# More warm-up products at three places of the recurrent attention

## The chip, the cores and the metric

The kernel runs on all 8 cores of one Trainium2 chip. Cores 0 to 3 are one die, 4 to 7 the other. The time of a run is that of its slowest core, in microseconds on the device; a version is measured by the median of several runs. The cores exchange nothing: each computes its own tile of 128 rows of the output, and repeats what it needs of the other rows.

## The reference

Two batches of 512 positions with 128 features pass through a decoder of six blocks, each followed by a residual sum and a layer norm. The change lies in the fourth, a recurrent attention by the delta rule:

```python
def step(S, inp):
    qt, kt, vt, bt = inp
    pred = jnp.einsum('bhk,bhkv->bhv', kt, S)
    vd = bt[..., None] * (vt - pred)
    S = S + kt[..., None] * vd[..., None, :]
    o = jnp.einsum('bhk,bhkv->bhv', qt, S)
    return (S, o)
...
x = _layernorm(x + _L0_attn_ref(x, ...))     # attention over 2 positions
x = _layernorm(x + _L0_xattn_ref(x, ctx, ...))
x = _layernorm(x + _L0_ffn_ref(x, ...))      # 1 shared and 8 routed experts
x = _layernorm(x + _L1_attn_ref(x, ...))     # 4 heads, keys of 32, values of 64; the scan over step
x = _layernorm(x + _L1_xattn_ref(x, ctx, ctx, ...))
x = _layernorm(x + _L1_ffn_ref(x, ...))      # 1 shared and 8 routed experts
```

## The kernel before, in words

The program is written out by hand, one instruction list for each engine: PE (TensorE), DVE (VectorE), ACT (ScalarE), POOL (GpSimd), and SP, which issues the transfers. An engine runs its list in order; what sets the order between engines are waits on semaphores. No planner or pool moves anything.

The recurrent attention works in chunks. The 512 positions of a core are HT = 4 tiles of 128, each of CT = 4 chunks of CH = 32, so NC = 16 chunks in all, with GH = 4 heads of GK = 32 key and GV = 64 value columns. Each chunk is first brought into a form in which it only needs the state S (32 x 64 per head) at its start: the products of `in_chunks` (L1649) give U and W for each chunk, which ACT and DVE copy out of PSUM (`d_u`, `d_w`; DVE's copies are L1244 and L1245, semaphore `d_uw`). Then, on PE:

- the W of the last tile is turned by a transpose (L1670), "the turned W";
- L1675: 64 products of 32x32x32 give the matrices M, by which each chunk passes the state on; ACT and DVE copy them out negated (`d_m`; DVE's is L1248);
- `d_new` (L1684) puts what a chunk adds to the state into its PSUM bank, four products of 32x32x64 a chunk, four chunks ahead of its use; the first four chunks come before step 1;
- the steps n = 1 to 14: four products of 32x32x64 (L1713), one for each head, multiply M by the state; DVE adds the old state (L1257; for n = 0 a copy, L1255) and signals `d_state`, for which PE's next step waits. Beside that PE does `d_new` for a later chunk, or in the last tile (n of 12 and more) `d_against_state` (L1695), sixteen records a step;
- at L1730 the outputs of the last tile follow.

An fp32 product is two matmul records in the trace, each with a weight load.

At 23 places `keep_warm` issues products that nobody reads: a tile `warm` of fp16 zeros times itself, into a bank or a part of one that is free (L1352). The list W at the top of the program says how many at each place:

```python
            def keep_warm(n, bank, w=512, at=0, start=True):

                for _ in range(n):
                    mm(ps[:, bank, at:at + w], warm[:, 0:128], warm[:, 0:w], start=start, stop=True,
                       skip_group_check=not start)
...
            keep_warm(W[17], 7)
            pe.wait_ge(s("d_uw"), 2)
...
            keep_warm(W[18], SB[2], 2 * P, 2 * P, False)
            pe.wait_ge(s("d_m"), 2)
            for n in range(1, NC - 1):
...
                keep_warm(W[9] if n < CT * OT else W[21], SB[(n + 2) % len(SB)], 2 * P, 2 * P, False)
```

OT is 3, so W[9] counts for the steps 1 to 11 and W[21] for 12 to 14. The products of W[17] have 512 columns, those of W[18], W[9] and W[21] have 256.

Of the kernel before, what the change touches and what calls it, by code (L numbers as in the profile page):

```python
# [57 lines left out]
KB = GH * GK + GH  # L58


W = (28, 2, 4, 14, 8, 22, 4, 1, 19, 3, 3, 12, 8, 3, 17, 3, 0, 5, 6, 0, 3, 2, 4, 4, 3)


XS, WS, HS = 2.0 ** 10, 2.0 ** 6, 2.0 ** 4
# [29 lines left out]
def program(nc, a):  # L94
    ctx = ExitStack()
    with ctx:
# [157 lines left out]
        def s(name):  # L254
            if name not in sems:
                sems[name] = sem(name)
            return sems[name]
# [31 lines left out]
        def need(eng, *names):  # L289
            for n in names:  # L290
                if n in LATER_NAMES:

                    eng.wait_ge(s("in_later"), 16 * len(LATER))
                elif n in BEHIND_NAMES:
                    eng.wait_ge(s("in_behind"), 16 * len(BEHIND))
                else:
                    eng.wait_ge(s("in_" + n), 16)
# [1041 lines left out]
        def _(pe):  # L1339
            mm = nc.tensor.matmul  # L1340

            def turn(use, src, tiles=range(HT)):

                for n, t in enumerate(tiles):
                    pe.wait_ge(s("z_ready"), TILES_BEFORE[use] + n + 1)
                    ins = nc.tensor.transpose(ps[:, TURN_BANK[use], 128 * n:128 * n + 128], src[:, t, :], ident[:, :])  # L1346
                ins.then_inc(s("turned"), 1)
# [8 lines that stand above are left out]
            pe.wait_ge(s("warm"), 1)  # L1356
            keep_warm(W[0], 7)
            need(pe, "ident")
            turn(A, z)
            keep_warm(W[23], 5)  # L1360
            need(pe, "wa")
            pe.wait_ge(s("xT_ready"), A + 1)
            mm(ps[:, 0, :], wa[:, 0, :], xT[:, :], start=True, stop=True).then_inc(s("a_q_ps"), 1)
            turn(AD, a_zo)
            keep_warm(W[24], 5)
            pe.wait_ge(s("xT_ready"), AD + 1)
# [43 lines left out]
            def b_out_values(g):  # L1410

                pe.wait_ge(s("b_fold"), B_FOLD["vT"] + 2)
                if g == 1:
                    pe.wait_ge(s("a_yadd"), 1)
                for k in range(4 * g, min(4 * g + 4, XK)):
                    ps_k = ps[:, (3, 5, 4)[g], P * (k - 4 * g):P * (k - 4 * g) + P]
                    pairs = [p for p in range(XP) if k in over(p)]
                    for p in pairs:
                        ins = mm(ps_k, vT(p, k), wxo[:, p, :], start=(p == pairs[0]), stop=(p == pairs[-1]))  # L1419
                ins.then_inc(s("b_fold_ps"), 1)  # L1420

            need(pe, "wxo")
            b_out_values(0)
            keep_warm(W[1], 6)
            turn(X, z)
            keep_warm(W[2], 7)
            pe.wait_ge(s("xT_ready"), X + 1)
# [68 lines left out]
            for i in range(1, NI):  # L1496
# [10 lines left out]
                elif i < LAG:  # L1507
                    keep_warm(W[22], 6)

# [404 lines left out]
```

## Time and profile before

| | |
|---|---|
| three timed runs | 221.72, 222.52, 223.12 us; median 222.52 |
| the profiled execution's own time | 221.22 us |
| its span (first to last instruction) of the slowest core, core 1 | 219.4 us |
| spans of cores 0 to 7 | 209.8, 219.4, 216.6, 219.3, 217.5, 218.7, 210.2, 218.2 us |
| busy share on core 1 | PE 92%, DVE 61%, ACT 59%, POOL 30% |
| warm-up products (L1352) on core 1 | 212 products, 54.6 us |

Between the span and the execution's time lie 1.8 us. The profile is of one execution. A busy PE isn't PE at its peak, since matmuls overlap and their ends are modelled; the granted clock is given as a share of 2.4 GHz, 1.00 or, at 1.2 GHz, 0.50, and a number between is the mean of a stretch that holds both.

### The profile page before, as it was taken

What the parts mean: (1) busy time and instruction counts of PE and PEld (TensorE: products, weight loads), DVE (VectorE), ACT (ScalarE), POOL (GpSimd) and SP (SyncE); (2) the same over time, 40 slices, a digit from 0 to 9 for tenths busy, and PEclk for the clock granted to TensorE, in tenths of its full rate; (3) what the DMA queues carried; (4) which work ended last, traced back from release to release, by engine and by line L of the source; (5) the groups of instructions that cost most, each with busy time, mean ns of one, the idle gap of its engine ahead of it and who ended that gap; (6) DMA issues with size and microseconds to landing.
All of it is one profiled execution on the core that took longest, in us unless ns stands there. A gap on an engine that the chain in (4) does not pass through costs nothing.

```text
span 219.4 us, 5809 instructions; the slowest of 8 cores (209.8 to 219.4 us)
## 1 busy us (share of the span) xinstructions
PE 201.2 (92%) x2422; PEld 139.3 (63%) x2422; DVE 132.9 (61%) x394; ACT 129.2 (59%) x277; POOL 66.7 (30%) x57
## 2 busy tenths in 40 slices
PE   7999999798699999999999998998899998979982
PEld 2438975676674577777779467496545553847881
DVE  2725977866737595979899879923111134145974
ACT  2036889987342999989999966831710031504460
POOL 7300004999920000000100105299650012001561
PEclk9999999999889999999999999999855579999999
DMA  4999996003292000203033000000000000000000
GB/s 123 230 355 344 236 336 196 7 0 108 73 267 93 0 3 0 86 26 100 12 110 108 1 3 4 0 7 3 6 0 3 3 0 0 3 0 0 3 4 13
DMA packets 7379, 15.73 MB, mean 72 GB/s; under 512 B 1955, under 2 KB 4235, under 8 KB 7256
## 3 DMA queue, kind: packets, MB, share of 16 engines
q1 hardware_dynamic: 7352, 15.35, 23.2%
q8 instruction: 19, 0.31, 0.6%
q14 instruction: 8, 0.07, 0.1%
HBM read 15.28 MB, written 0.07 MB: 70 GB/s over the span
## 4 chain that ended last, share of the span: by engine, by line
PE 67%; POOL 10%; DVE 10%; ACT 7%; issue 4%; POOLq 0%; DVEq 0%; ACTq 0%
PE ps L1352 14%; PE ps L1549 11%; PE ps L1536 11%; POOL arena L436 5%; PE ps L1649 4%; POOL cwf L448 3%; PE ps L1713 2%; PE ps L1346 2%; ACT arena L722 2%; PE ps L1419 2%; POOL arena L443 2%; ACT arena L604 2%; PE ps L1802 1%; PE ps L1684 1%; PE ps L1632 1%
## 5 line engine op out<-in xcount | busy, mean ns | idle before, releaser
L1352 PE MATMUL ps<-warm 128*128 128x512 f16 (+1 forms) x212 | 54.6, 402 | 1.2 <-DVE warm L993 1.2
L1352 PEld LDWEIGHTS ps<-warm 128*128 128x128 f16 x212 | 20.9, 106 | 22.6 <-issue 6.7
L430 POOL TENSOR_TENSOR rt<-rt,minus_half 128x1 f32<-128x1 f32 (+2 forms) x9 | 6.8, 753 | 80.5 <-DVE rt L1114 44.1
L1097 DVE SCALAR_TENSOR_TENSOR arena<-hid,arena 128x512 f16<-128x512 f32 x36 | 23.5, 688 | 6.1 <-ACT arena L658 6.0
L1549 PEld LDWEIGHTS ps<-cwf,arena 128*128 128x128 f16 x432 | 24.8, 98 | 1.9
L1549 PE MATMUL ps<-cwf,arena 128*128 128x128 f16 x432 | 25.4, 219 | 0.0
L653 ACT ACTIVATE hid<-ps,fb 128x512 f32<-128x512 f32 x36 | 24.0, 690 | 2.3 <-PE ps L1536 2.2
L1536 PE MATMUL ps<-arena,cwf 128*128 128x512 f16 x108 | 24.8, 379 | 0.0
L436 POOL TENSOR_TENSOR arena<-arena,sm 128x616 f32<-128x616 f32 x8 | 13.6, 1698 | 28.1 <-DVE sm L1060 28.0
L658 ACT ACTIVATE arena<-hid 128x512 f16<-128x512 f32 x36 | 21.8, 637 | 0.0
L1536 PEld LDWEIGHTS ps<-arena,cwf 128*128 128x128 f16 x108 | 10.3, 98 | 11.2
L604 ACT ACTIVATE arena<-ps,sm 128x77 f32<-128x77 f32 x64 | 14.9, 386 | 0.5 <-DVE sm L1055 0.5
L1491 PE MATMUL ps<-arena 128*128 128x128 f32 (+1 forms) x80 | 11.2, 293 | 2.9 <-DVE arena L1051 2.9
L1257 DVE TENSOR_TENSOR arena<-ps,arena 128x64 f32<-128x64 f32 x14 | 3.1, 224 | 16.3 <-PE ps L1713 16.3
L1491 PEld LDWEIGHTS ps<-arena 128*128 128x128 f32 (+1 forms) x80 | 10.4, 204 | 3.7 <-DVE arena L1051 3.4
L1086 DVE SCALAR_TENSOR_TENSOR pre<-ps,comb,pre 128x128 f32<-128x128 f32 x40 | 11.7, 342 | 1.2 <-PE ps L1549 0.8
L499 POOL TENSOR_TENSOR arena<-arena 128x1152 f16<-128x1152 f32 x5 | 11.7, 2365 | 1.7 <-ACT arena L540 1.7
L749 ACT ACTIVATE arena<-ps 128x128 f32<-128x128 f32 x2 | 0.6, 278 | 18.6 <-PE ps L1730 18.6
L1802 PE MATMUL ps<-hid,arena 128*128 128x128 f16 x162 | 10.5, 219 | 0.9 <-DVE hid L1320 0.9
L1447 PE MATMUL ps<-arena,xT 128*128 128x308 f32 x32 | 10.6, 421 | 0.0
L533 ACT ACTIVATE arena<-arena 128x1152 f16<-128x1152 f32 x9 | 10.4, 1156 | 0.0
L1802 PEld LDWEIGHTS ps<-hid,arena 128*128 128x128 f16 x162 | 9.4, 98 | 1.5 <-DVE hid L1320 1.2
(293 smaller groups left out, 365.0 us busy)
## 6 DMA issues: line engine op xcount, KB each, us to landing
arena<-in_fw SPq DMA_DIRECT2D x9, 576.0 KB, 4.5
arena<-in_cw SPq DMA_DIRECT2D x5, 512.0 KB, 19.3
hid<-in_cw SPq DMA_DIRECT2D x4, 512.0 KB, 10.1
wx<-in_wxkv SPq DMA_DIRECT2D x1, 768.0 KB, 7.9
tabs<-in_tabs SPq DMA_DIRECT2D x1, 764.0 KB, 18.6
wx<-in_wxq SPq DMA_DIRECT2D x1, 512.0 KB, 8.7
wx<-in_wxo SPq DMA_DIRECT2D x1, 512.0 KB, 9.0
rows<-in_rows SPq DMA_DIRECT2D x1, 452.0 KB, 16.8
```

The costliest lines, as they stand in the source:

```text
L436: nc.gpsimd.tensor_tensor(unit(u), unit(u), per_head(u, B_RS).unsqueeze(2).to_broadcast([P, UH, CTX]), ALU.mult).then_inc(s("b_prob"), 1)
L499: nc.gpsimd.tensor_tensor(fw[:, 1, e, :], f_stage[:, e % FSLOTS, :], fw[:, 0, e, :], ALU.subtract).then_inc(s("f_split_pool"), 1)
L604: ins = nc.scalar.activation(unit(u)[:, j, :], score_ps(u)[:, j // UC, j % UC, :], ACT.Exp, bias=per_head(u, B_MAX)[:, j:j + 1])
L653: nc.scalar.activation(hid[:, g % 2, c, :], ps[:, c, :], ACT.Gelu_apprx_tanh, bias=fb1[:, g, c:c + 1], scale=1.0 / (XS * WS)).then_inc(s(" ...
L658: nc.scalar.activation(hp[:, g % 2, 0, c - 1, :], hid[:, g % 2, c - 1, :], ACT.Copy, scale=HS).then_inc(s("c_high"), 1)
L1086: ins = nc.vector.scalar_tensor_tensor(pre[:, t, :], y, by, pre[:, t, :], ALU.mult, ALU.add)
L1097: nc.vector.scalar_tensor_tensor(hp[:, g % 2, 1, c, :], hid[:, g % 2, c, :], HS, hp[:, g % 2, 0, c, :], ALU.mult, ALU.subtract).then_inc(s ...
L1352: mm(ps[:, bank, at:at + w], warm[:, 0:128], warm[:, 0:w], start=start, stop=True, skip_group_check=not start)
L1491: ins = mm(ps[:, Y_BANK[t], 0:128], b_pT[0:w, k, :], b_vo[0:w, k, :], start=(k == 0), stop=(k == XK - 1))
L1536: ins = mm(ps[:, c, :], cw[:, p, g, 128 * c:128 * c + 128], xs[:, q, :], start=(i == 0), stop=(i == 2))
L1549: ins = mm(ps[:, 4 + g % 2, 128 * t:128 * t + 128], hp[:, g % 2, p, c, 128 * t:128 * t + 128], cw[:, q, g, F0 + D * c:F0 + D * c + D], sta ...
L1802: ins = mm(ps[:, 2 + 2 * (g % 2) + up, P * c:P * c + P], fw[:, p, g, o:o + P], f_xs[:, q, :], start=(i == 0 and c == 0), stop=(i == 2), sk ...
```

## The change

Three numbers of the list W change: W[9] from 3 to 4, W[17] from 5 to 8, W[18] from 6 to 12. No other line does.

```diff
-W = (28, 2, 4, 14, 8, 22, 4, 1, 19, 3, 3, 12, 8, 3, 17, 3, 0, 5, 6, 0, 3, 2, 4, 4, 3)
+W = (28, 2, 4, 14, 8, 22, 4, 1, 19, 4, 3, 12, 8, 3, 17, 3, 0, 8, 12, 0, 3, 2, 4, 4, 3)
```

On PE, in front of the turned W (L1670) and up to the second step; L1352 are the warm-up products, L1713 a step, - is before and + is now:

```order
 L1649 MATMUL ps<-hid,cwf 32x96 x64
-L1352 MATMUL ps<-warm 128x512 x5
+L1352 MATMUL ps<-warm 128x512 x8
 L1670 MATMUL ps<-ident,arena 128x128
 L1675 MATMUL ps<-arena 32x32 x64
 L1684 MATMUL ps<-arena 32x64 x16
-L1352 MATMUL ps<-warm 128x256 x6
+L1352 MATMUL ps<-warm 128x256 x12
 L1713 MATMUL ps<-arena,cwf 32x64 x4
 L1684 MATMUL ps<-arena 32x64 x4
-L1352 MATMUL ps<-warm 128x256 x3
+L1352 MATMUL ps<-warm 128x256 x4
```

Nothing changes its place; the two rows of warm-up products get longer, by three and by six.

On PE, from step 10 to step 12, where the new number ends:

```order
 L1713 MATMUL ps<-arena,cwf 32x64 x4
 L1684 MATMUL ps<-arena 32x64 x4
-L1352 MATMUL ps<-warm 128x256 x3
+L1352 MATMUL ps<-warm 128x256 x4
 L1713 MATMUL ps<-arena,cwf 32x64 x4
 L1684 MATMUL ps<-arena 32x64 x4
-L1352 MATMUL ps<-warm 128x256 x3
+L1352 MATMUL ps<-warm 128x256 x4
 L1713 MATMUL ps<-arena,cwf 32x64 x4
 L1695 MATMUL ps<-arena,wx 32x64 x8
```

Each of the steps 1 to 11 has one product more behind it, the steps 12 to 14 keep two. The lists of the other engines are the same.

## Rows read from the trace of the kernel before

**Rows 1.** The page's granted clock of PE, in tenths, 40 slices of the span.
```profile
PEclk9999999999889999999999999999855579999999
```

**Rows 2.** The list of cores: span and mean granted clock.
```profile
core 0: 209.8 us, clock 0.988
core 1: 219.4 us, clock 0.944
...
core 6: 210.2 us, clock 0.987
```

**Rows 3.** Stretches on core 1: busy us by engine, granted clock, DMA.
```profile
core 1: us, PE busy (x) PEld busy (x) DVE busy (x) ACT busy (x) POOL busy (x), PEclk, DMA share, GB/s
...
157.00:159.00 2.00, 1.88 (x32) 1.08 (x33) 0.45 (x2) 1.97 (x3) 1.52 (x1) 0.59 0.03 8
159.00:165.00 6.00, 6.00 (x94) 3.02 (x93) 0.90 (x4) 0.66 (x1) 3.18 (x2) 0.50 0.00 0
...
176.00:180.00 4.00, 4.00 (x45) 1.65 (x45) 1.58 (x5) 1.15 (x4) 0.41 (x1) 0.77 0.00 0
```

**Rows 4.** Timeline of PE, core 1: start us, us, engine, line.
```profile
153.06 0.33 PE L1670 MATMUL ps<-ident,arena 128*128 128x128 f32 x1
...
154.98 0.83 PE L1352 MATMUL ps<-warm 128*128 128x256 f16 x6
155.74 0.30 PE L1713 MATMUL ps<-arena,cwf 32*32 32x64 f32 x5
157.12 0.24 PE L1713 MATMUL ps<-arena,cwf 32*32 32x64 f32 x2 [1.08 <-issue]
...
158.13 0.33 PE L1713 MATMUL ps<-arena,cwf 32*32 32x64 f32 x4
...
158.71 0.82 PE L1352 MATMUL ps<-warm 128*128 128x256 f16 x3
159.45 0.33 PE L1713 MATMUL ps<-arena,cwf 32*32 32x64 f32 x4
...
177.30 0.88 PE L1730 MATMUL ps<-arena 32*32 32x64 f32 x32
```

**Rows 5.** Timeline of PE, core 0.
```profile
152.18 0.33 PE L1670 MATMUL ps<-ident,arena 128*128 128x128 f32 x1
...
153.97 0.83 PE L1352 MATMUL ps<-warm 128*128 128x256 f16 x6
154.73 0.30 PE L1713 MATMUL ps<-arena,cwf 32*32 32x64 f32 x5
155.97 0.24 PE L1713 MATMUL ps<-arena,cwf 32*32 32x64 f32 x2 [0.94 <-issue]
...
157.01 0.50 PE L1352 MATMUL ps<-warm 128*128 128x256 f16 x3
157.44 0.26 PE L1713 MATMUL ps<-arena,cwf 32*32 32x64 f32 x4
...
167.93 0.65 PE L1730 MATMUL ps<-arena 32*32 32x64 f32 x32
168.51 0.82 PE L1352 MATMUL ps<-warm 128*128 128x512 f16 x3
```

**Rows 6.** Timeline of PE, core 2: the pause in step 1.
```profile
155.69 0.24 PE L1713 MATMUL ps<-arena,cwf 32*32 32x64 f32 x2 [1.63 <-issue]
```

**Rows 7.** Timeline of DVE, core 0.
```profile
151.44 0.68 DVE L1245 COPY arena<-ps 128x512 f32<-128x512 f32 x1
...
154.11 0.21 DVE L1255 COPY arena<-ps 128x64 f32<-128x64 f32 x1
...
157.11 0.23 DVE L1257 TENSOR_TENSOR arena<-ps,arena 128x64 f32<-128x64 f32 x1 [0.51 <-PE ps L1713]
157.89 0.22 DVE L1257 TENSOR_TENSOR arena<-ps,arena 128x64 f32<-128x64 f32 x1 [0.55 <-PE ps L1713]
```

**Rows 8.** DMA queues of core 1 from 152 to 158 us.
```profile
q8 instruction: 1, 0.02, 1.0%
```

## The prediction

> **What bounds the kernel now.** I read the row of the granted TensorE clock first. The clock stands at full rate (2.4 GHz) for most of the span; one stretch, about 159 to 181 us, reads five to seven tenths [rows 1]. That view is of the slowest core, so the list of cores comes next. It holds two kinds of core. Core 0 took 209.8 us and core 6 took 210.2, with mean clocks of 0.988 and 0.987. The slowest, core 1, took 219.4 with 0.944 [rows 2]; five others are between 216.6 and 219.3. The metric is the slowest core, so it is set by the cores that lose the clock. The table by stretches says where: core 1 is at 0.59 in 157 to 159 us and at 0.50 (1.2 GHz) from 159 on [rows 3]; a mean of 0.988 on core 0 leaves no room for such a stretch.
>
> The PE timelines say what that costs. The same piece of program, from the turned W (L1670) to the outputs of the last tile (L1730), runs from 153.06 to 177.30 on core 1, which is 24.24 us [rows 4], and from 152.18 to 167.93 on core 0, which is 15.75 us [rows 5]. The difference is 8.5 us, against 9.6 us between the two spans. A step of the recurrence lasts 1.32 us at the low clock (158.13 to 159.45 on PE) [rows 4] and 0.78 us at the high one (157.11 to 157.89 on VectorE) [rows 7].
>
> The loss begins at one place. Ahead of the first step stand the 32x32 products of L1675 and L1684, then six warm-up products, then the first five matmul records of step 1; then PE stands for 1.08 us in the middle of one group of four products, and the profile names no releaser, only "issue" [rows 4]. Core 0 stands there too, for 0.94 us, and kept its clock [rows 5]; core 2 for 1.63 us, and lost it [rows 6]. So losing the clock here is a near thing: the same program does either. The clock did not come back in the steps of core 1. The page shows it low in the slices up to about 176; 176 to 180 reads 0.77 [rows 1, 3], and there the 512-column warm-up products stand, behind the last step and ahead of L1730 at 177.30 [rows 4].
>
> **The change, part by part.** Only PE's stream changes: 3 + 6 + 11 warm-up products more, no wait, no data product and no transfer.
>
> Three more ahead of the turned W (5 to 8, 512 columns). One costs 0.21 us at the high clock: three of 512 columns take 0.82 us and three of 256 take 0.50, so 256 columns are 0.32/3 = 0.11 us and 512 are twice that [rows 5]. The turned W waits for a copy of VectorE that ended at 151.44 + 0.68 = 152.12 [rows 7], and started at 152.18 [rows 5]. So the data is there as the old five end, nothing is left to hide behind, and the three cost 3 x 0.21 = 0.64 us. The lower bound is 0.58, if the 0.06 is cover; the upper 0.64.
>
> Six more ahead of the first step (6 to 12, 256 columns). Six take 0.83 us and three take 0.50 on core 0, so one costs 0.11 us and the six 0.66 [rows 5]. The step's own data is no cover: the first state was written by 154.11 + 0.21 = 154.32, before step 1 began at 154.73 [rows 5, 7]. The cover can only be the pause. The only transfer of core 1 in 152 to 158 us is one packet of 0.02 MB on q8, the instruction queue [rows 8]. I read the pause as PE waiting for its next block of instructions, after a run of short ones, since it cuts a group that has no wait inside. Then it starts at a fixed place of the instruction stream and ends at a time. The change puts 18 instructions (nine products, each a weight load and a matmul) in front of that place. It now stands after the first five records of step 1 and their five or six weight loads; 18 instructions earlier is three or four products before the end of the twelve. So eight or nine of the twelve run before the pause and three or four behind it, about 0.4 us, and the records of step 1 that ran ahead of it also come behind, 0.05 to 0.1. I take 0.45 us; the bounds are 0 (all in the pause) and 0.66 (none).
>
> The Trainium skill, page "Runtime: NRT & Kernel Launch", section "Instruction fetch mechanics", says that instructions are refilled in blocks of 16 KiB and that crossing a block is mostly hidden. By its "mostly hidden" the pause would be some latency of the data and the six would disappear in it: 0 in place of 0.45 us. The row of 1.08 us in the middle of a group speaks for a crossing that is not hidden, so my sum keeps 0.45.
>
> One more in each of the steps 1 to 11 (3 to 4, 256 columns). In a step at the high clock VectorE ends its add at 157.11 + 0.23 = 157.34 and PE goes to the next step at 157.44 with no idle time noted, straight off its last warm-up product; VectorE is the one that waits, 0.55 us a step [rows 5, 7]. So PE's own row sets the step, and the fourth product adds its whole 0.11: 11 x 0.11 = 1.2 us. The lower bound is 0, if the add were what PE waits for; I take the upper end since no idle time is noted. At the low clock three take 0.82 us [rows 4] against 0.50, so one costs 0.11 us more, 0.21 in all, and 11 are 2.3 us.
>
> What it may give back is the clock: 8.5 us on core 1, and as much at most on cores 3, 5 and 7. Does it hold on every core? The work around the pause that fills the whole array is what the change adds. On core 1, from 153.06 to 157.12, it was the turned W and six products, 0.33 + 0.83 us out of 4.1; it gets 0.66 more inside and 0.64 more right in front. Between core 0, which held, and core 1, which fell, the pause differs by 0.14 us. Additions of 0.6 us on both sides are well past that difference. They are less than the 0.69 us between core 2's pause and core 0's, though, so a core with a long pause is the open case.
>
> **The sum.** Core 1 with the clock held: 219.4 - 8.5 = 210.9 us, the slowest of the eight by the same subtraction (core 3: 210.8). Plus 0.64 + 0.45 + 1.2 = 213.2. The execution's time was 221.2 for a span of 219.4, so 1.8 lies around it: 215.0 us. The profiled execution is 1.3 us under the median of the three timed runs, 222.5; some of that will be in the new runs too. I forecast 215.5 us. With the bounds of the terms this case reaches from 213 to 217.5.
>
> **The rivals.**
> *The clock still falls on some core and stays down through the steps (slower).* One core is enough, as the slowest counts. Its place is the pause in step 1, which is filled on one side only, and it decides from a pause somewhere between those of core 1 and core 2. Then nothing is given back: 219.4 + 0.64 + 0.45 + 2.3 + 1.8 = 224.6 against this execution's 221.2, so 3.4 us more, 226 on the median. For it: core 2's 1.63 us [rows 6], and that six of eight cores lost it before. Against it: cores 0 and 6 held without any help. 0.16.
> *It falls on some core, and comes back in the steps.* Each step gets a fourth full-array product, and before, the clock came back where such products stood in a longer row [rows 3]. Half of the 8.5 us then stays lost: 215.5 + 4.3 is about 220, from 217.5 to 222.5. 0.12.
> *The clock holds, but the gain is eaten*, by a block of instructions that comes late at a new place now that all later blocks begin 18 to 40 instructions earlier. A second pause of 1 to 1.6 us in the steps, whose 14 cycles then take 0.78 + 0.11 us each, gives 216.5 to 217. It is inside the first case's range and is counted there; for more than that I have no row.
> *It does nothing:* the falls have another cause than too little work (a limit shared between cores, say), cores hold or lose as before, and only the products' price is left, the same 226 us as in the first rival. I count 0.04 for it. The last 0.08 is for times between, 220.3 to 224.7, in which cores differ from run to run.
>
> **How the numbers follow.** The clock holds on all cores: 0.60. It falls and stays: 0.20 with the case that it does nothing. It falls and returns: 0.12. Between: 0.08. The likeliest is the first, 215.5 us. The range has to take in the first and most of the return case: 212.5 to 222.5, which leaves out the first rival and the case that it does nothing. A time within 1% of 222.5, which is about what a measurement of this kernel can tell from no change, is 220.3 to 224.7. Faster than that: 0.60 and 0.10 of the return case, 0.70. Within: the other 0.02 and the 0.08 between, 0.10. Slower: 0.20.
>
> **What the profile of the changed kernel would show.** The mean clock of every core at 0.98 or above, spans near 211 to 213.5 us, and no stretch at 0.50 between 150 and 180 us. The step cycle at 0.89 us. The turned W 0.6 us later behind a row of eight. The pause inside the twelve products, with three or four behind it. It would prove me wrong if one core showed 0.50 in the steps; if the step stayed at 0.78 us (the add was the bound); or if the pause stood where it was or was gone, in which case the reading of it as a late block of instructions falls.

## The result, and the profile after

The changed kernel takes 215.36 us, the median of four runs (215.09 to 215.75), against 222.56 us before (221.72 to 223.12). The ratio is 0.968, with a 95% interval of 0.964 to 0.973: 3.2% faster, and 0.14 us beside the forecast. A ratio with an interval leaves out the runs over 1.5% above the fastest of the same kernel, and a core that loses its clock here can put a run among those, so the lists below hold every run but two (230.1 and 237.4 us, in two different experiments), in which two to four cores of one die stood at 0.82 to 0.87.

The page's row of the granted clock, of core 6, now the slowest (214.0 us), in 40 slices:

```profile
PEclk9999999999979999999999999999969999999997
```

The row of low slices of [rows 1] is gone; one slice, about 155 to 160 us, reads six, and one near 60 us seven. The list of cores, which answers to [rows 2]:

```profile
core 0: 212.5 us, clock 1.000
core 1: 212.6 us, clock 0.996
core 2: 213.7 us, clock 0.986
...
core 6: 214.0 us, clock 0.978
core 7: 213.0 us, clock 1.000
```

Eight cores within 1.8 us (cores 3, 4 and 5, left out here, took 212.5, 212.4 and 212.2), where before they were 9.6 us apart. The cores that had held the clock got slower, 209.8 to 212.5 on core 0; the others got much faster, 219.4 to 212.6 on core 1. PE's timeline on core 1, which answers to [rows 4] and, for a core that holds the clock, to [rows 5]:

```profile
151.57 1.90 PE L1352 MATMUL ps<-warm 128*128 128x512 f16 x8
153.31 0.27 PE L1670 MATMUL ps<-ident,arena 128*128 128x128 f32 x1
...
155.04 1.05 PE L1352 MATMUL ps<-warm 128*128 128x256 f16 x8
156.97 0.60 PE L1352 MATMUL ps<-warm 128*128 128x256 f16 x4 [0.88 <-issue]
157.50 0.26 PE L1713 MATMUL ps<-arena,cwf 32*32 32x64 f32 x4
...
158.38 0.26 PE L1713 MATMUL ps<-arena,cwf 32*32 32x64 f32 x4
...
159.26 0.26 PE L1713 MATMUL ps<-arena,cwf 32*32 32x64 f32 x4
...
170.73 0.65 PE L1730 MATMUL ps<-arena 32*32 32x64 f32 x32
```

The pause now cuts the row of twelve: eight run, PE stands for 0.88 us, four run. Step 1 follows with no pause of its own. A step lasts 0.88 us (158.38 to 159.26), and the stretch from the turned W to L1730 17.42 us (153.31 to 170.73). VectorE on core 1 answers to [rows 7]:

```profile
152.04 0.68 DVE L1245 COPY arena<-ps 128x512 f32<-128x512 f32 x1
...
158.83 0.22 DVE L1257 TENSOR_TENSOR arena<-ps,arena 128x64 f32<-128x64 f32 x1 [0.65 <-PE ps L1713]
```

Its copy ends at 152.72 and the turned W starts at 153.31, 0.59 us later, where it was 0.06. In the steps it waits 0.65 us for PE where it waited 0.55: PE is what sets the step.

Core 6 is different. Its stretches (columns as in [rows 3]) and its timeline:

```profile
155.00:157.00 2.00, 0.85 (x9) 0.59 (x7) 0.01 (x1) 1.97 (x3) 0.52 (x1) 0.98 0.00 0
157.00:160.00 3.00, 3.00 (x41) 1.63 (x40) 0.36 (x2) 2.30 (x3) 2.84 (x2) 0.50 0.03 5
160.00:171.00 11.00, 11.00 (x266) 6.84 (x268) 2.79 (x13) 0.00 (x0) 1.85 (x1) 0.98 0.01 3
```

```profile
152.92 0.27 PE L1670 MATMUL ps<-ident,arena 128*128 128x128 f32 x1
...
156.85 0.98 PE L1352 MATMUL ps<-warm 128*128 128x256 f16 x4 [1.15 <-issue]
...
172.09 0.65 PE L1730 MATMUL ps<-arena 32*32 32x64 f32 x32
```

It lost the clock as a pause of 1.15 us ended, stood at 1.2 GHz from 157 to 160 us, and got 2.4 GHz back inside the steps, which core 1 of the kernel before did not. Core 6's stretch from the turned W to L1730 is 19.17 us (152.92 to 172.09); core 1's, with a pause 0.27 us shorter, 17.42. So the loss was about 1.5 us. Core 2 had a pause as long and kept the clock; its timeline, and then its stretches:

```profile
155.82 1.05 PE L1352 MATMUL ps<-warm 128*128 128x256 f16 x8
158.02 0.60 PE L1352 MATMUL ps<-warm 128*128 128x256 f16 x4 [1.16 <-issue]
```

```profile
55.00:60.00 5.00, 3.10 (x18) 2.91 (x17) 3.45 (x8) 1.83 (x9) 5.00 (x4) 0.76 0.22 49
60.00:65.00 5.00, 4.94 (x36) 3.96 (x35) 1.61 (x5) 2.47 (x4) 1.15 (x1) 0.89 0.95 270
155.00:160.00 5.00, 3.85 (x150) 2.83 (x137) 0.90 (x4) 4.32 (x5) 2.24 (x2) 1.00 0.03 7
```

Its 0.986 comes from another place, 55 to 65 us. The clock falls there on some cores of the kernel before too (0 and 6, which hold it in the steps, and 1 and 3), so the change is not needed for it. It costs about 1.2 us (core 2's 213.7 against 212.5, the mean of the six cores with neither loss, 212.2 to 213.0). Core 6 had both losses. Without the one in the steps it would be near 212.5, and core 2 would set the time at 213.7: of the 1.5 us only 0.3 reach the result.

The length of the pause does not say which core falls. Core 7 of the kernel before had a pause as short as that of core 0, which held, and read 0.50 from 157 us on; core 3 of the changed kernel had a longer one than core 6, and kept 1.00:

```profile
155.90 0.30 PE L1713 MATMUL ps<-arena,cwf 32*32 32x64 f32 x2 [0.94 <-issue]
```

```profile
156.86 0.60 PE L1352 MATMUL ps<-warm 128*128 128x256 f16 x4 [1.43 <-issue]
```

### The profile page after: what moved, and what is told of

It reads as the page before. It is cut to its first block, busy times and chain, and to the rows that moved or that the text cites. A ratio compares the mean times of both kernels' runs of the same rounds, so it can differ in the third digit from the quotient of the medians.

```text
span 214.0 us, 5849 instructions; the slowest of 8 cores (212.2 to 214.0 us)
## 1 busy us (share of the span) xinstructions
PE 196.2 (92%) x2442; PEld 138.3 (65%) x2442; DVE 133.1 (62%) x394; ACT 129.1 (60%) x277; POOL 66.8 (31%) x57
## 4 chain that ended last, share of the span: by engine, by line
PE 67%; POOL 11%; DVE 10%; ACT 7%; issue 4%; POOLq 0%; DVEq 0%; ACTq 0%
PE ps L1352 13%; PE ps L1549 11%; PE ps L1536 11%; POOL arena L436 5%; PE ps L1649 4%; POOL cwf L448 3%; PE ps L1346 2%; ACT arena L722 2%; PE ps L1419 2%; POOL arena L443 2%; ACT arena L604 2%; PE ps L1713 2%; PE ps L1802 1%; PE ps L1632 1%; PE ps L1762 1%
## 5 line engine op out<-in xcount | busy, mean ns | idle before, releaser
L1352 PE MATMUL ps<-warm 128*128 128x512 f16 (+1 forms) x232 | 53.3, 371 | 2.3 <-DVE warm L993 1.2
L1352 PEld LDWEIGHTS ps<-warm 128*128 128x128 f16 x232 | 22.2, 103 | 22.9 <-issue 5.4
L507 POOL TENSOR_TENSOR hid<-hid 128x384 f16<-128x384 f32 x8 | 7.2, 914 | 8.9 <-ACT hid L779 8.9
## 6 DMA issues: line engine op xcount, KB each, us to landing
wx<-in_wxq SPq DMA_DIRECT2D x1, 512.0 KB, 10.2
```

## The experiments

Ten kernels, and two of them once more (the changed one and inside_6). Where one was timed, its kernel before ran beside it on the same chip: 221.7 us in the median for the first four, 221.5 for the next, 222.5 and 221.3 for the last ones. In the table, "low" counts the runs in which some core took 217 us or more. As one low core is enough to make a run low, the last column counts cores: those of 216 us or more, out of eight times the runs. With three products in the steps (early_w9 counted in) that line is sharp: of 640 cores none lies between 214.3 and 216.2 us.

| kernel | W[17], W[18], W[9] | runs, us | low | cores |
|---|---|---|---|---|
| before | 5, 6, 3 | 220.7 to 224.4 (every comparison) | all | 236 of 320 |
| w17_only | 8, 6, 3 | 220.0, 221.0, 221.1, 221.2, 222.5 | 5 of 5 | 20 of 40 |
| w9_only | 5, 6, 4 | 219.9, 220.9, 221.3, 221.7 | 4 of 4 | 12 of 32 |
| w18_only | 5, 12, 3 | 213.6, 214.9, 219.7, 220.7 | 2 of 4 | 2 of 32 |
| no_w9 | 8, 12, 3 | 214.4, 215.2, 222.5, 223.0 | 2 of 4 | 4 of 32 |
| after (first chip) | 8, 12, 4 | 215.1, 215.2, 215.5, 215.8 | 0 of 4 | 0 of 32 |
| after_again | 8, 12, 4 | 214.8, 215.9, 216.2, 216.6, 219.5, 220.2 | 2 of 6 | 2 of 48 |
| no_w17 | 5, 12, 4 | 214.3, 214.5, 214.6, 215.4, 216.2, 216.2 | 0 of 6 | 0 of 48 |
| w18_16 | 5, 16, 3 | 213.4, 213.5, 213.7, 214.9, 216.0, 223.2 | 1 of 6 | 1 of 48 |
| early_w9 | 5, 12, 4 to step 4 | 214.0, 214.3, 215.7, 221.2, 222.0, 222.7 | 3 of 6 | 3 of 48 |
| inside_same | 5, 4 inside + 2, 3 | 216.1, 219.7, 221.0, 221.4 | 3 of 4 | 4 of 32 |
| inside_6 | 5, 6 inside + 6, 3 | 213.4, 213.5, 214.5, 215.2, 215.4 | 0 of 5 | 0 of 40 |
| inside_6_again | the same | 213.8, 213.9, 214.2, 215.0, 215.5, 215.6 | 0 of 6 | 0 of 48 |
| inside_6_w9 | 5, 6 inside + 6, 4 | 214.7, 215.4, 215.7, 216.0, 216.1 | 0 of 5 | 0 of 40 |

**One part alone.** Each part of the change by itself, on the kernel before.

```diff
-W[17], W[18], W[9] = 5, 6, 3
+W[17], W[18], W[9] = 8, 6, 3     # w17_only
+W[17], W[18], W[9] = 5, 12, 3    # w18_only
+W[17], W[18], W[9] = 5, 6, 4     # w9_only
```

> Only the three products ahead of the turned W are added (5 to 8); the rest is the kernel before. Theory: the clock is lost because PE does little full-array work right around the pause in step 1; products that stand more than 2 us ahead of it, with the short products between, do not help. Then most cores lose the clock as before, and the three cost 0.64 us: 223 us, between 222.3 and 224, no gain. The pause, if it belongs to a place in the stream, stands 6 instructions earlier, after the second or third record of step 1. Rival: any more full-array work in the neighbourhood holds the clock; then 210.9 + 0.64 + 1.8 = 213.3 us.

Median 221.12 us, ratio 0.996 (0.987 to 1.004): no gain, though under the 222.3 to 224 expected. Cores of the profiled run that lost the clock took 217.3 to 218.2 us, the others 210.1 to 210.3. The pause, on core 6 of this kernel:

```profile
154.45 0.29 PE L1713 MATMUL ps<-arena,cwf 32*32 32x64 f32 x2
155.77 0.32 PE L1713 MATMUL ps<-arena,cwf 32*32 32x64 f32 x3 [1.02 <-issue]
```

It stands after the second record of step 1, where it stood after the fifth: six instructions earlier in the stream, as expected. The rival (any work nearby holds the clock on all cores) falls, since every run is low. That the three do nothing for the clock is not shown: 20 of 40 cores are low here, against 42 of 56 of the kernel before beside it. One low core is enough, so nothing of that reaches the time.

> Only the six products ahead of the first step are added (6 to 12); the rest is the kernel before. Theory: these alone hold the clock, since they stand right at the pause. The stream is now only 12 instructions longer there, so the pause should stand after the 11th or 12th of the twelve, and nearly all of the six lie inside what was idle: cost 0 to 0.3 us. Time 210.9 + 0.2 + 1.8 = 212.9 us, 212.7 to 213.6, which is 2 to 2.5 us under the changed kernel. Rival: all three places are needed; then some core loses the clock and the time is 222 to 223.5 us.

Two runs at 213.6 and 214.9, two at 219.7 and 220.7. Neither theory was right as written: the twelve hold the clock on nearly every core, but not on every core of every run. In the profiled run core 6 was the only one to lose it (217.8 us; the others 209.8 to 211.6). Its timeline and its stretches:

```profile
154.06 1.37 PE L1352 MATMUL ps<-warm 128*128 128x256 f16 x11
156.61 0.27 PE L1352 MATMUL ps<-warm 128*128 128x256 f16 x1 [1.18 <-issue]
```

```profile
157.00:159.00 2.00, 2.00 (x56) 1.22 (x42) 0.64 (x3) 1.70 (x2) 2.00 (x2) 0.94 0.04 8
159.00:165.00 6.00, 6.00 (x94) 3.02 (x93) 0.94 (x5) 0.00 (x0) 2.25 (x1) 0.50 0.01 3
165.00:171.00 6.00, 6.00 (x102) 3.19 (x88) 1.12 (x5) 0.00 (x0) 0.00 (x0) 0.50 0.00 0
```

The pause is after the eleventh of the twelve, as counted. The clock fell behind the pause, in the first steps, and stayed at 0.50 to the end of them.

> Only the fourth product in each of the steps 1 to 11 is added (3 to 4); the rest is the kernel before. Theory: the clock falls at the pause on most cores as before, but it comes back within the steps, as core 6 of the changed kernel showed it, so that a core loses only a few us of full clock: 215.5 to 219 us. Rival 1: that return was the exception and a fallen core stays low to the end of the steps: 222.5 + 2.3 = 224.8 us. Rival 2: the products keep it from falling at all: 210.9 + 1.2 + 1.8 = 213.9 us.

Median 221.06 us, ratio 0.995 (0.985 to 1.005). The clock falls in the pause or up to 1.7 us behind it on seven of eight cores in the profiled run, and comes back on all seven within the steps, but after very different times. The list of cores, then core 2, one of the quick ones, and core 6, the slowest, in stretches:

```profile
core 1: 210.8 us, clock 0.996
core 2: 214.0 us, clock 0.983
...
core 6: 219.1 us, clock 0.951
```

```profile
155.00:157.00 2.00, 0.46 (x12) 0.30 (x13) 0.00 (x0) 1.97 (x3) 0.65 (x1) 0.61 0.00 0
157.00:161.00 4.00, 4.00 (x51) 2.06 (x54) 0.67 (x3) 1.49 (x2) 4.00 (x2) 0.50 0.02 4
161.00:165.00 4.00, 4.00 (x81) 2.48 (x80) 0.90 (x4) 0.00 (x0) 0.04 (x1) 0.84 0.02 4
165.00:171.00 6.00, 6.00 (x164) 3.73 (x165) 1.57 (x7) 0.00 (x0) 0.00 (x0) 1.00 0.01 3
```

```profile
165.00:171.00 6.00, 6.00 (x88) 3.18 (x81) 0.90 (x4) 0.00 (x0) 0.00 (x0) 0.50 0.02 3
171.00:176.00 5.00, 5.00 (x118) 2.85 (x104) 1.12 (x5) 0.00 (x0) 0.00 (x0) 0.75 0.01 3
```

The seven stayed at 1.2 GHz for 6.8 us (cores 2, 5 and 7), 10.2 (core 4), 13.7 (0 and 3) and 17.1 (6). From the turned W to L1730 they took 2.6 to 6.9 us more than core 1, which held, where a core of the kernel before lost 8.5. So the return is real (rival 1 falls, and rival 2 too), but it can come late. The slowest core sets the time, and each of the four runs had one at 218.2 us or more, so the time, which I had put at 215.5 to 219, is no better than before.

**One part left out.**

```diff
-W[17], W[18], W[9] = 8, 12, 4
+W[17], W[18], W[9] = 8, 12, 3    # no_w9
+W[17], W[18], W[9] = 5, 12, 4    # no_w17
```

> The changed kernel without the fourth product in the steps (W[9] back to 3; 8 ahead of the turned W and 12 ahead of the first step stay). Theory: the two other places hold the clock on most cores only; a core on which it falls at the pause, as on core 6 of the changed kernel, now has nothing that brings it back, so in some runs the slowest core shows 0.50 through the steps and takes 8 to 9 us more, 222 to 223 us; a run in which no core falls takes 215.4 - 1.2 = 214.2 us. Rival: the fourth product does nothing for the clock, and every run is at 214.0 to 214.4 us.

214.4 and 215.2 in two runs, 222.5 and 223.0 in two, as the theory had it: in the third run three cores were low (220.2 to 220.7 us, mean clock 0.953 or 0.954), in the fourth one (221.3, 0.938). The rival falls. The profile is of a run without a fall in the steps. Its slowest core, 213.4 us with a mean clock of 0.981, lost the clock near 60 us alone, for 6.8 us there. With two low runs in four, this kernel alone does not tell its rate from the changed kernel's two in ten. All runs with twelve products ahead of the first step tell a little more: 7 of 14 are low where the fourth product is missing or ends at step 4 (w18_only, no_w9, early_w9), and 2 of 16 where it stands in all eleven steps.

> The changed kernel without the three products ahead of the turned W (W[17] back to 5; 12 ahead of the first step and 4 in the steps stay). Theory: these three only cost time and move the pause three products forward, to where fewer of the twelve stand ahead of it. Without them the pause stands after the 11th of the twelve, as in the run with the twelve alone, and the step's fourth product does the rest: every run holds or regains the clock, 215.4 - 0.64 - 0.3 = 214.4 us, 213.9 to 214.9. Rival: the three are part of what holds the clock; then some runs have a core low for longer and take 217 us or more, and the spread of the runs is as wide as with the twelve alone (213.6 to 220.7).

Six runs of 214.3 to 216.2, median 215.0, none with a low core; the changed kernel on the same chip had a median of 216.4, with two runs in six at 219.5 and 220.2. The medians are 1.4 us apart, the lowest runs 0.5 us (214.3 and 214.8), so the price of 0.64 us agrees; that the rest is the falls of the kernel beside it is likely, not shown. With twelve products behind them, nothing shows that the three help to hold the clock (0 of 48 cores low without them, 2 of 48 with them). The pause is back after the eleventh product:

```profile
154.52 1.38 PE L1352 MATMUL ps<-warm 128*128 128x256 f16 x11
156.80 0.27 PE L1352 MATMUL ps<-warm 128*128 128x256 f16 x1 [0.91 <-issue]
```

The expected upper end was 214.9. The two runs of 216.2 had a core at 214.4 us with a mean clock of 0.978 or 0.980. They have no profile, and a mean of that size can be a fall in the steps that came back, the loss near 60 us, or both, as core 6 had above.

> The changed kernel itself, on the same chip as the three others, for a fair comparison. 215.4 us, 215.0 to 215.8, with no core low for more than a few us in any run.

None of the six is within 215.0 to 215.8. Four lie around the first result, at 214.8 to 216.6; the two of 219.5 and 220.2 do not: a core took 217.6 and 218.3 us with a mean clock of 0.964. That is what the cores of w9_only with a late return had (0.961 to 0.966 in its profiled run), so I take it for one; these two runs have no profile. In the profiled run core 2 fell behind a pause of 1.16 us and was back after 3.4 us, as core 6 above, while core 4 kept the clock through a pause of 1.70 us. The first four runs had no late return.

**Can the way back be had for less?**

```diff
+W[17], W[18], W[9] = 5, 16, 3    # w18_16
-                keep_warm(W[9] if n < CT * OT else W[21],
+                keep_warm((4 if n <= 4 else W[9]) if n < CT * OT else W[21],     # early_w9, with 5, 12, 3
```

> Sixteen products ahead of the first step, nothing else (W[18] 6 to 16; 5 and 3 stay). In the run with twelve, the one core that lost the clock lost it some 2 us behind the pause, with one product and the first steps there. Theory: four more products behind the pause keep it, at a cost of 4 x 0.11 = 0.44 us: 213.6 + 0.4 = 214.0 us in every run. Rival: only the fourth product in the steps makes it safe, since a core that falls has no way back with three; then some of the runs are at 220 to 222 us again.

Five runs of 213.4 to 216.0 and one of 223.2, in which core 2 took 221.4 us. That is one low run in six, against two in four with twelve products, too few to tell the two rates apart. The theory, 214.0 us in every run, does not hold; the rival, under which some runs are low, is the closer one.

> Twelve products ahead of the first step and a fourth product in the steps 1 to 4 only (steps 5 to 11 keep three, the turned W its five). Theory: the fourth product matters right behind the pause, where the falls come, and the later seven cost 7 x 0.11 = 0.77 us for nothing: 214.4 - 0.8 = 213.6 us in every run. Rival: it matters as the way back for a core that has fallen, which takes several steps; then some runs have a core low through the steps and take 219 to 222 us.

Three of six runs low. Their low cores took 219.4 to 220.9 us with a mean clock of 0.953 or 0.954, like those of no_w9, so the fourth product in the first four steps neither prevented the fall nor brought the clock back in time. How many of the eleven steps need it was not tried.

**Is the pause a late block of instructions, and can it be shortened?** The pause sits in the stream wherever the count says. Ahead of it there is another pause, inside L1649; on core 1 of the kernel before:

```profile
150.08 1.85 PE L1649 MATMUL ps<-hid,cwf 32*32 32x96 f32 x79 [0.61 <-issue]
```

From that one to the next stand 79 records of L1649, 5 warm-up products, the turned W, 128 records of L1675, 32 of L1684, 6 warm-up products and 5 records of step 1: 256. In the changed kernel they are 79, 8, 1, 128, 32 and 8, again 256. It is 256 on every core of the profiled runs of the kernel before, w17_only, w18_only and the changed one, whatever the records are. On the kernel before two packets come on the instruction queue between the two pauses, and on its eight cores the second pause ends 2.2 to 2.8 us behind the start of the last packet. A late block of instructions does just that; a wait for data would not follow a count of records.

The last three kernels put longer products ahead of it in place of shorter ones, inside the row of 64 short products:

```diff
@@ d_mt, L1675 @@
                 for t in range(HT):
                     for h in range(GH):
                         ins = mm(...)
+                if c == 2:
+                    keep_warm(4, 7)      # inside_same, with W[18] = 2; 6 in inside_6, with W[18] = 6
```

> As many instructions as the kernel before: four of the six products ahead of the first step go to the inside of the row of short products (L1675, behind its third quarter) and have 512 columns there in place of 256; two stay; 5 and 3 as before. Theory: the pause waits for a block of instructions that comes at its own time, so it keeps its place (after the fifth record of step 1) and its end, and gets shorter by the added work, 4 x (0.21 - 0.11) = 0.43 us: about 0.5 to 1.4 in place of 0.94 to 1.84. The first step ends no later, the time of a core that holds the clock stays at 209 to 210.5 us of span, and fewer cores lose it than before, though still some: 219 to 222 us. Rival: the pause is a latency that follows the short products or the step's data; it keeps its length, and all that follows is 0.43 us later.

The instruction count up to the pause is that of the kernel before. Core 1:

```profile
153.41 1.04 PE L1352 MATMUL ps<-warm 128*128 128x512 f16 x4
...
155.12 0.39 PE L1352 MATMUL ps<-warm 128*128 128x256 f16 x2
155.61 0.30 PE L1715 MATMUL ps<-arena,cwf 32*32 32x64 f32 x5
156.58 0.24 PE L1715 MATMUL ps<-arena,cwf 32*32 32x64 f32 x2 [0.67 <-issue]
```

(L1715 is the step, L1713 before.) The pause has kept its place, after the fifth record and 256 records behind the one in L1649, and is 0.26 to 0.81 us long on seven cores and too short to be noted on one, against 0.94 to 1.63 us on all eight before (the expectation's 1.84 stands in no row). It got shorter by more than the 0.43 us expected: PE reaches it 3.70 to 3.83 us behind the start of the turned W, where it was 2.85 to 2.98, and it ends 4.09 to 4.64 us behind it, where it was 3.79 to 4.60. It ends 2.2 to 2.8 us behind the last packet of instructions, as before. A pause that follows the data would have kept its length. The cores that hold the clock in the steps span 209.5 to 211.2 us, but for core 7 (212.9), which lost it near 60 us for 6.8 us.

Three of four runs are still low, but the cores tell more: 4 of 32 are low, against 69 of 88 of the kernel before beside it, with as many instructions and as many products. So longer products in that row, with the shorter pause that comes with them, keep the clock on most cores; with three products in the steps that isn't enough for a run. Which of the two counts, the work or the shorter pause, this experiment can't say, as it changes both.

> Six products of 512 columns inside L1675, six of 256 ahead of the first step, 5 ahead of the turned W and 3 in the steps. The stream up to the pause is as long as with the twelve ahead of the first step, so the pause stands at the same place in it, here after the fifth of the last six, and is 6 x 0.11 = 0.65 us shorter: 0.4 to 1.1 us. Theory: with 0.65 us more work and 0.65 us less of standing no core loses the clock: every run at 213.0 to 214.0 us, although the steps have only three products. Rival: a core now and then falls all the same and then has no way back: one or two runs of six at 220 to 223 us.

Five runs of 213.4 to 215.4, none low, though three lie over the expected 214.0. The slowest cores of the two slowest runs, 213.4 and 213.5 us with a mean clock of 0.981 and 0.982, look like the core of no_w9 that lost the clock near 60 us alone; these runs have no profile. Core 6, with the longest pause of the eight:

```profile
153.94 1.47 PE L1352 MATMUL ps<-warm 128*128 128x512 f16 x6
...
156.08 0.72 PE L1352 MATMUL ps<-warm 128*128 128x256 f16 x5
157.35 0.27 PE L1352 MATMUL ps<-warm 128*128 128x256 f16 x1 [0.56 <-issue]
```

It is 0.56 us here, 0.28 to 0.29 on three others and not noted on four, after the fifth of six as expected. No core of this profiled run is under 0.992.

> The version with six products inside L1675, six ahead of the first step, 5 ahead of the turned W and 3 in the steps, once more, to see whether its steps hold the clock in further runs although they have no way back. If the shorter pause is what counts: every run at 213.4 to 215.5 us, median 214.4. If the five runs so far were luck: one or two of the six at 220 to 222 us with a core low through the steps.

Six more runs, 213.8 to 215.6, median 214.6, none low. In the 11 runs no core took more than 213.8 us.

> The same with the fourth product in the steps 1 to 11. Theory of the shorter pause: no core falls, and the fourth product costs its 1.2 us: 214.3 us, 214.0 to 214.8, in every run. If cores do fall now and then, they come back within the steps, and some runs are at 215 to 216.5, as without the three products ahead of the turned W (214.3 to 216.2).

Five runs of 214.7 to 216.1, none low: about 1.2 us behind the same kernel with three products in the steps, which is the price of the eleven. Four of the five are over the expected 214.8. In the profiled one, 216.0 us, no core fell in the steps, and the slowest, core 7, lost the clock near 60 us for 6.8 us. Where the fall is prevented, the way back is only a cost.

So inside_6 beats the kernel before: median 214.5 us over its 11 runs, ratio 0.965 (0.961 to 0.970) and, in the second comparison, 0.968 (0.961 to 0.975). It had nothing near the 219 to 220 us that the changed kernel shows at times. That it beats the changed kernel too is likely, not shown: the two never ran in one comparison (214.5 against 215.4 and 216.4 us), their ratios overlap, and no low run in 11 against two in ten can be chance.

## Why the prediction came out, and what in it was wrong

**The bound.** Right. What set the time were the cores that lost the clock between the pause and the end of the steps; the 8.5 us came back on core 1 (219.4 to 212.6 us is 6.8, and 8.5 less the price of the products, 1.7, is the same). The experiments bear it out core by core: 236 of 320 cores were low before, 2 of 80 in the changed kernel.

**Three products ahead of the turned W, 0.64 us.** Price right: the turned W starts 0.59 us behind VectorE's copy. Their use was overrated. I counted them as "0.64 more right in front" and as half of the additions that would hold the clock. Alone they gave 0.996 (20 of 40 cores low instead of 42 of 56), and without them the kernel is 1.4 us faster in the median on the same chip, with no low run in six. Besides, six instructions more move the pause three products forward in the row of twelve, so that fewer stand ahead of it; that this does harm is not shown.

**Six products ahead of the first step, 0.45 us, and the pause as a late block of instructions.** Right, in place (eight products before it, four behind), and the same count held in w17_only, w18_only and no_w17. That the pause gets shorter when its block takes longer, and still ends 2.2 to 2.8 us behind the last packet of instructions, was shown by inside_same. From the turned W to L1730 a holding core takes 17.42 us for 15.75: 1.67 more, where the sum had 0.45 + 1.2 = 1.65. The rule of the Trainium skill (page "Runtime: NRT & Kernel Launch", section "Instruction fetch mechanics") that crossing a block is mostly hidden does not hold at this place. On core 0 of the kernel before PE runs the 171 records from L1675 to the pause in 2.60 us, while the packets on the instruction queue, two for 256 records, come 3.4 us apart, and on the eight cores PE waits 0.94 to 1.63 us. Half way between the two pauses, inside L1675, the trace agrees with the rule: no core of the kernel before shows a pause there.

**A product more in the steps, 1.2 us.** Price right: VectorE waits 0.10 us more per step, and the step is 0.88 us. What I did not see is what it is for. I had it as a cost with a small chance (0.12) of being a way back. It is the way back. With three products none of the 13 fallen cores in the profiled runs (the kernel before, w17_only, w18_only, inside_same) had its clock back before the last step was done, at 174.8 us or later; with four all nine had it back by step 11 (w9_only seven cores, the changed kernel one in each of two profiled runs). The return cost about 1.5 us in the changed kernel, not the half of 8.5 that I gave that rival; in w9_only it cost 2.6 to 6.9.

**"The clock holds on all cores", 0.60.** This step failed in part, though the time came out. I had written that one core at 0.50 in the steps would prove me wrong, and core 6 is that core; its mean, 0.978, is also under the 0.98 that I had given for every core. It did not hold there, and in two of ten runs of the changed kernel a core was low long enough for 219.5 and 220.2 us. The argument had its flaw in the margin: I set the 0.14 us between the pauses of cores 0 and 1 against the 0.6 us that were added, as if the length of the pause parted cores that hold from cores that fall. Core 7 of the same trace fell with core 0's 0.94 us, and the changed kernel held with 1.43. The better account is: the twelve keep the clock on nearly every core (2 of 32 low in w18_only), and the steps' fourth product returns it on the rest, in the two profiled cases after 3.4 us. The time was right all the same, since a quick return is cheap, and that it came within 0.14 us is partly luck: the same kernel's next six runs had a median of 216.4.

**The sum.** 213.2 us of span against 212.6 on core 1 and 214.0 on core 6; 1.8 us lie around it, as before.

**The rivals.** Falls and stays: not seen in the changed kernel, but it is what no_w9, w18_only, w18_16 and early_w9 do in some runs, at 219.7 to 223.2 us; I had 226 with the fourth product in place, and there every fallen core in a profile was back before the price was paid in full. That the falls have a cause which products at this place don't touch: falls, since the share of low cores went from 236 of 320 to 2 of 32 by six products alone, and to 4 of 32 by longer ones.

What stays open: why one core loses the clock and another with the same pause does not (cores 6 and 2 of the changed kernel, 1.15 and 1.16 us); whether the work ahead of the pause or its shorter length keeps the clock; whether late returns are rare in the changed kernel, and common in w9_only, only because fewer of its cores fall; and why a return takes 3.4 us at one time and 17 at another. No experiment here told these apart.

## What to carry to other kernels

When the slowest core sets the time, read the granted clock of every core before anything else, and look for the one place where it falls; then price the warm-up products there separately from those that stand elsewhere. Ask of each whether it prevents the fall, brings the clock back, or does neither, and test it by leaving it out in at least six runs: three or four can easily miss a fall that shows in one run of five, and even six can. Count the low cores and not only the low runs, since a change that helps five cores of six leaves the time as it was. A row of very short instructions can outrun its own supply. A longer product put into that row cost little here, as PE would have waited for the next block anyway: from the turned W to L1730 the holding cores of inside_same took 15.78 to 16.33 us, those of the kernel before 15.75. It was also worth more there than at the end of the row, with no low run in 11 (inside_6) against four in eight (w18_only and no_w9).

## What the runs showed of the hardware that was not expected

- PE stands for 0.94 to 1.63 us in the kernel before, 256 matmul records (each with its weight load) behind the pause ahead of it. The place follows the number of instructions exactly (shifts of 6, 12 and 18 instructions moved it by just that), and the end does not follow the work: as PE took 0.85 us longer up to it, 0.26 to 0.81 us of it were left.
- A core's clock can fall to 1.2 GHz with PE idle for no more than 0.81 us in one piece in the nine us ahead of the fall (core 4 of inside_same, at 160.1 us), and it can hold through a piece of 1.70 us (core 4 of after_again). It can fall as late as 2 us behind the pause, with PE shown as busy (core 6 of w18_only: 0.94 in 157 to 159 us, then 0.50).
- Once down, it stayed down through all the steps with three warm-up products of 256 columns, 17.1 or 20.5 us on 13 cores of 13, though PE is shown as busy nearly all the time; with four it came back on nine of nine after 3.4 to 17.1 us.
- A second loss of the clock, near 60 us, behind a wait of 1.9 us for VectorE (L1051) that every core has, costs about 1.2 us (more where it lasts 6.8 us in place of 3.4) on none to four cores of a profiled run, with or without the change. Of inside_6_again's profiled run, for one, cores 0 and 2 had it. It is the next thing to look at; no experiment here was made on it.
- Products of zeros count for the clock: all the warm-up products are of an fp16 tile of zeros, and six more of them took the low cores from 42 of 56 to 2 of 32 (w18_only and the kernel before beside it).
